# ScalarE issues the y scratch stores of the tap and Gram stage on its own DMA queue

**Profile.** One profiled execution on the slowest core, in us unless ns is written; L12 is line 12 of the kernel. 1 busy time (PEld: TensorE's weight loads), 2 busy tenths in 40 slices (PEclk: granted clock), 3 DMA queues, 4 the chain that ended last, 5 costly groups with the idle time before them and its releaser, 6 DMA issues. The chain is left out here.

```text
span 5973.3 us, 264369 instructions
## 1 busy us (share of the span) xinstructions
PE 5170.1 (87%) x107186; PEld 4340.5 (73%) x107186; DVE 3755.0 (63%) x7968; ACT 2913.6 (49%) x6260; POOL 1678.5 (28%) x1682
## 2 busy tenths in 40 slices
PE   0799989888998899888989898989998899978887
PEld 0577767777777777776777677767777777867777
DVE  6665666566656766576656665666567665555655
ACT  0453445344544445344534453445444453467777
POOL 7102620064005600361017300740056003811111
PEclk9899999999999999999999999999999999988988
DMA  5898889887997899788978798889977996699998
GB/s 158 214 254 217 228 218 254 213 222 207 253 240 208 212 238 252 203 216 227 254 206 232 206 255 217 225 212 241 251 205 213 235 250 177 173 275 294 307 295 263
DMA packets 1677458, 1377.17 MB, mean 231 GB/s; under 512 B 1295776, under 2 KB 1474800, under 8 KB 1657200
## 3 DMA queue, kind: packets, MB, share of 16 engines
q1 hardware_dynamic: 1651184, 1266.80, 79.2%
q0 software_dynamic: 25600, 100.67, 5.9%
HBM read 819.34 MB, written 547.90 MB: 229 GB/s over the span
## 5 line engine op out<-in xcount | busy, mean ns | idle before, releaser
L895 PE MATMUL bank<-bands,space 128*128 128x48 f16 x76032 | 2120.0, 184 | 262.3 <-issue 170.3
L895 PEld LDWEIGHTS bank<-bands,space 128*128 128x128 f16 x76032 | 2058.9, 98 | 337.3 <-issue 203.5
L1233 DVE TENSOR_TENSOR space<-bank,space 128x512 f16<-128x512 f32 (+1 forms) x1280 | 810.3, 639 | 610.0 <-ACT space L719 606.4
L719 ACT ACTIVATE space<-bank 128x512 f16<-128x512 f32 (+1 forms) x1280 | 716.9, 560 | 824.8 <-PE bank L880 435.2
L735 ACT ACTIVATE rows_sp<-bank 128x384 f16<-128x384 f32 (+1 forms) x1056 | 497.6, 481 | 914.4 <-PE bank L895 910.2
L1248 DVE TENSOR_TENSOR rows_sp<-bank,rows_sp 128x384 f16<-128x384 f32 (+1 forms) x1056 | 556.4, 544 | 597.3 <-ACT rows_sp L735 590.1
L672 POOL MEMSET space<- 128x384 f32 x8 | 3.3, 418 | 2991.6 <-DVE m L1335 2991.6
L880 PE MATMUL bank<-xa_hi,w 128*128 (+1 forms) x2048 | 629.7, 389 | 100.3 <-DVE xb L1226 69.8
L1618 ACT ACTIVATE mixed_out<-bank,shift,t_sd 128x128 f32<-128x128 f32 x1536 | 556.6, 474 | 172.3 <-PE bank L1600 128.9
L880 PE MATMUL bank<-xb,w 128*128 (+1 forms) x2048 | 625.9, 388 | 3.5 <-issue 3.5
L955 PE MATMUL bank<-m,rows_sp 128*128 128x192 f16 x5120 | 590.1, 249 | 24.7 <-DVE space L1268 16.6
(11 more groups left out here) (154 smaller groups left out, 8438.8 us busy)
## 6 DMA issues: line engine op xcount, KB each, us to landing
y_scratch<-space SPq DMA_DIRECT2D x768, 288.0 KB, 7.6
space<-y_scratch SPq DMA_DIRECT2D x176, 864.0 KB, 6.6
space<-y_scratch SPq DMA_DIRECT2D x88, 1728.0 KB, 7.8
space<-yv_scratch SPq DMA_DIRECT2D x176, 864.0 KB, 4.6
stage<-in_x SPq DMA_DIRECT2D x480, 256.0 KB, 4.2
zin<-z_scratch SPq DMA_DIRECT2D x64, 1536.0 KB, 7.7
out<-mixed_out POOLq DMA_DIRECT2D x64, 1536.0 KB, 9.1
z_scratch<-space SPq DMA_DIRECT2D x168, 576.0 KB, 5.2
```

The lines of the kernel that those rows point to most:

```text
L719: nc.scalar.activation(slab[:, :, 0, 1:1 + W], rows(bank[:, 0:nr * W]), ACT.Copy).then_inc(y_hi, 1)
L895: last = nc.tensor.matmul(bank[:, i * BAND:i * BAND + nr * TC], tile[:, g_in + i, dx:dx + W], bands[:, w_low, g_band + i, dx, 0:nr * TC], ...
L1233: nc.vector.tensor_tensor(slab[:, :, 1, 1:1 + W], rows(bank[:, 0:nr * W]), slab[:, :, 0, 1:1 + W], ALU.subtract).then_inc(y_split, 1)
```

**Old kernel.**

| | before |
|---|---|
| time, median of 3 runs (lowest to highest) | 5969.12 us (5960.76 to 5972.48) |
| time of the profiled execution | 5974.93 us |
| its span | 5973.3 us |
| mean granted TensorE clock | 0.952 |
| TensorE matmul busy | 5170.1 us (87%) |
| VectorE busy | 3755.0 us (63%) |
| ScalarE busy | 2913.6 us (49%) |
| DMA queue 1, share of 16 engines | 79.2% |
| y stores issued by SyncE | 768 of 288.0 KB, median 7.6 us from issue to landing |

**Computes.**

```python
# layer 0: channel attention
qkv = einsum('bchw,oc->bohw', groupnorm(x), w_qkv)              # 1x1 convolution, 192 -> 576 channels
qkv = conv(qkv, w_dw, 3x3, padding='SAME', groups=3 * 192)      # depthwise
q, k, v = split(qkv); q, k = l2norm(q), l2norm(k)               # rows of 128 * 128 pixels, 4 heads of 48 channels
attn = softmax(einsum('bhcn,bhdn->bhcd', q, k) * temperature)
x = x + einsum('bchw,oc->bohw', einsum('bhcd,bhdn->bhcn', attn, v), w_proj)
# layer 1: each channel convolved along the width, kernel wrapped round and as wide as the image
x = x + conv(concat([g, g[..., :-1]], -1), kernel, groups=192) + bias      # g = groupnorm(x)
```

**Change tried.** The body of `store_y` becomes `store_units(engine, b, slot)`, shared by two engines. In the stage for v and ahead of the first image SyncE still calls it at the same places. In the turns of the q and k stage SyncE no longer issues the stores; ScalarE does, on its own queue, between its other work: the store of block j-1 after the high half of block j, and that of the last block after one tap bank of the next tile part (in the third quad of a turn: at once).

```diff
+        def store_units(engine, b, slot):
+            for n, t, _, slab, stored, _ in slot:
+                c0, c1 = BLOCKS[t]
+                engine.wait_ge(y_split, 3 + unit(b, n, t) + 1)
...
+                if c1 - c0 == P:
+                    engine.dma_start(dst, slab).then_inc(stored, 16)
...
@@ SyncE, q_turn
-                store_y(b, q_slot(it, 0, late))
                 q_refill(b, u, 0, late, ahead)
...
                     load_tile(b, it + 1, 0, rows_for(it, 0))
-                store_y(b, q_slot(it, 1, late))
                 q_refill(b, u, 1, late, ahead)
...
-                store_y(b, q_slot(it, 2, late))
                 q_refill(b, u, 2, late, ahead)
                 if not final:
                     load_tile(b, it + 1, 1, rows_for(it, 1))
@@ ScalarE
+            def q_step(b, slot, at):
+
+                for j in range(3):
+                    y_high(b, slot[j:j + 1])
+                    if j:
+                        store_units(act, b, slot[j - 1:j])
+                    if at:
+                        normalise_hi(b, at, range(j, j + 1))
+                y_high(b, slot[3:])
+                return slot[2:]
@@ ScalarE, q_turn
-                step(b, q_slot(it, 0, late), b, q_norm(u, 0, late))
-                tile_high(b, it, 0, range(3, BANKS_T))
-                step(b, q_slot(it, 1, late), b, q_norm(u, 1, late))
-                tile_high(b, it, 1, range(0, BANKS_T))
+                made = q_step(b, q_slot(it, 0, late), q_norm(u, 0, late))
+                tile_high(b, it, 0, range(3, 4))
+                store_units(act, b, made)
+                tile_high(b, it, 0, range(4, BANKS_T))
+                made = q_step(b, q_slot(it, 1, late), q_norm(u, 1, late))
+                tile_high(b, it, 1, range(0, 1))
+                store_units(act, b, made)
+                tile_high(b, it, 1, range(1, BANKS_T))
                 if late and it == MAIN:
                     for t in range(NV):
                         act.wait_ge(y_stored[t], 16 + (b + 1) * LOADS * 16)
                         settled(act)
-                step(b, q_slot(it, 2, late), b, q_norm(u, 2, late))
+                store_units(act, b, q_step(b, q_slot(it, 2, late), q_norm(u, 2, late)))
```

More of the change, by code:

```diff
@@ L346, in conv_kernel @@
         ZERO_STORES = 2 * (B + 1)
+        def store_units(engine, b, slot):
+            for n, t, _, slab, stored, _ in slot:
+                c0, c1 = BLOCKS[t]
+                engine.wait_ge(y_split, 3 + unit(b, n, t) + 1)
+                first_row = n * LOAD_ROWS + 1
+                if c0 < QK:
+                    dst = y_dram[bass.ds(first_row, LOAD_ROWS), :, c0:c1, :].rearrange("r s p w -> p r s w")
+                else:
+                    dst = yv_dram[bass.ds(b, 1), bass.ds(first_row, LOAD_ROWS), :, c0 - QK:c1 - QK, :]\
+                        .rearrange("b r s p w -> p (b r) s w")
+                if c1 - c0 == P:
+                    engine.dma_start(dst, slab).then_inc(stored, 16)
+                else:
+                    for half in range(2):
+                        engine.dma_start(dst[:, half * HALF:(half + 1) * HALF],
+                                     slab[half * CB:(half + 1) * CB])\
+                            .then_inc(stored, 16)
         block = layer0_block.enter_context(nc.Block())
@@ L419, in after_stats @@
                 settled(sp)
[L421 to L437, removed]
             def rows_stored(b, quads):
@@ L535, in v_main @@
                 store_z(b, *before(it, 0), PAIRS_T)
-                store_y(b, v_units(u, 0))
+                store_units(sp, b, v_units(u, 0))
                 load_values(b, it + 1, 1, *values_for(u, 1))
@@ L542, in v_main @@
                     v_refill(b, u, 2)
-                store_y(b, v_units(u, 1))
+                store_units(sp, b, v_units(u, 1))
                 if ahead and last:
@@ L554, in v_open @@
                 units = v_units(u, 1)
-                store_y(b, units[0:2])
+                store_units(sp, b, units[0:2])
                 if ahead:
                     v_refill(b, u, 1)
-                store_y(b, units[2:3])
+                store_units(sp, b, units[2:3])
                 store_z(b, 0, 0, PAIRS_T)
@@ L577, in v_late @@
                             load_tile(b + 1, 0, 0, 2, range(s, s + 1))
-                        store_y(b + 1, ahead_units(it, s))
+                        store_units(sp, b + 1, ahead_units(it, s))
                         refill_norm(b + 1, (it - MAIN) * 2 + s + 1)
@@ L609, in _ @@
             for n in range(EARLY_Q):
-                store_y(0, [q_unit(n, t, None) for t in range(NQ)])
+                store_units(sp, 0, [q_unit(n, t, None) for t in range(NQ)])
                 after_norm(0, n + 1)
```

**Outcome.** Run time stayed within half a per cent, up by 0.42%.

| | before | after |
|---|---|---|
| time, median of 11 runs each (lowest to highest) | 5964.04 us (5949.20 to 5976.46) | 5990.44 us (5981.56 to 6004.13) |
| time of the profiled execution | 5974.93 us | 5987.19 us |
| its span | 5973.3 us | 5985.5 us |
| mean granted TensorE clock | 0.952 | 0.957 |
| layer 0, from the first tap matmul to the first matmul of layer 1 | 5063.0 us | 5078.9 us |

The change makes the kernel slower: the ratio is 1.0042, with a 95% interval of 1.0031 to 1.0054, about 25 us. The two profiled executions differ by 12 us, less than the medians, since layer 1, which the change doesn't touch, was 8 us shorter in the second (724.3 and 716.4 us). So single traces are used here for what happens where, and the timed ratios for how much it costs.

A forecast was written before the change was run, and what follows sets the result against it. TensorE (262.5 of 280 us busy) and the DMA engines (share 0.99) were taken as nearly full. Landing 1.5 to 2 us sooner minus 1.1 leaves 0.4 to 0.9; 0.5 us times 88 is 44 us, to 5925 us, between 5840 and 6040.

The forecast's parts named there:

- The stage was judged by its ordinary turns: q and k stage: 0.5 us gained per turn, times 88 turns (11 in each of 8 images), gives 44 us.
- Stores land sooner on a queue of their own: Ordinary turn: a store no longer behind SyncE's 1,728 KB load lands 1.5 to 2 us sooner, at the load's expense.
- The prediction's reason for leaving out an earlier issue: SyncE's y stores: the store was issued at once when its data were ready, so earlier issue isn't the gain.
- a sooner landing gives TensorE 0.5 us a turn: TensorE's wait for tap bank evacuation, about 1.0 us a turn: 0.5 us of it goes, 44 us over 88 turns.
- ScalarE pays 0.4 us per issue: ScalarE: 0.416 us an issue, two between the slab's release and the next tap evacuation, 0.8 us.
- The 0.3 us by which the first store was to start later: First store of a turn: starts about 0.3 us later on ScalarE, since it stands behind the next evacuation.
- The other side, as told: q and k stage: DMA engines limit, stores land no sooner, ScalarE pays 1.1 us a turn; about 97 us, 6066 us; slower: 0.35.

**Why the prediction was wrong.**

The prediction was 5925 us, 44 us faster; measured were about 25 us more, a ratio of 1.0042 (1.0031 to 1.0054). The time lies within the stated range of 5840 to 6040 us, on the other side of the kernel before.

**The main cause of the outcome** is six stores per image, those of the last four v blocks that the q and k stage makes. With only these on ScalarE and all others on SyncE the kernel took 1.0040 times the time before (1.0026 to 1.0055); with all of the change but these it took 0.9977 times (0.9961 to 0.9992). Two of them, the halves of a 64-channel block, take ScalarE 1.29 to 2.17 us just ahead of the last evacuation of the stage (0.62 us each at the least, the rest is a hold in the issue). That evacuation comes late, VectorE reaches its copy of the Gram matrix late, and TensorE, which has nothing else to do there, waits 1.85 to 2.60 us in seven of the eight images instead of 0.9 us. The clock is then at 1.2 GHz for 3.4 us where it stayed at 2.4 GHz before, and some of the later stretches at 1.2 GHz are longer. Over eight images the opening of the v stage (from the last Gram matmul to the first output matmul) takes 28.8 us more; idle time there grew by 10.1 us, and the time lost to the half clock by 20.4 us. That the six stores bring the loss is shown by the two runs. That half of it or more comes through the clock is read from single traces, and no run held the clock fixed: the kernel before and the three others that were no slower lost 25.6 to 32.4 us to the clock in the eight openings, the three slower ones 42.6 to 47.5 us.

**The stage was judged by its ordinary turns.** This is the step that failed. The prediction took nine turns in the middle of the stage and multiplied one turn's balance by 88. The last two are of another kind: they store blocks of v, of which each one with 64 channels goes in two half stores, and the last turn ends in a chain from ScalarE over VectorE to TensorE with no other work to fill it. In the middle of the stage a store that took 2.97 us to issue (the third of each turn's first quad) was absorbed: with the change in the nine ordinary turns alone the ratio was 0.9989 (0.9975 to 1.0004). Issues of 1.3 to 2.2 us at the end weren't.

**Stores land sooner on a queue of their own.** This was right in kind. The prediction said 1.5 to 2 us for the store that stood behind the 1,728 KB load. That store, the first of a turn, landed 8.1 us after its issue before and 7.0 us after (medians of 72), so 1.1 us sooner; over all stores of q and k blocks the median fell from 7.6 to 6.8 us. ScalarE's wait for landed stores fell by more, from 305.6 to 99.4 us in the whole trace, 2.3 us a turn. The prediction's reason for leaving out an earlier issue, that a store was issued at once when its data were ready, held for the first quad of a turn only. The first store of the second quad stood behind two 864 KB loads in SyncE's order and was issued 2.80 us after VectorE had written its data (median of 72); on ScalarE it's 0.19 us, and it landed 3.7 us after its data, where it had been 10.4 us. By the Trainium skill ("DMA: Bandwidth & Descriptors", section "Issuing engines are not separate DMA queues"), DMAs of all issuers run on the same 16 engines and interleave, and a second issuer saves only the time that it takes to start them. The trace agrees in part: the rate stayed at 247 GB/s (249 before), and the second quad's store did start sooner; but the store that had been issued at once also landed 1.1 us sooner, when it no longer shared a queue with the 1,728 KB load.

**That a sooner landing gives TensorE 0.5 us a turn.** Over-sized. TensorE's wait for the split tap banks went from 75.2 to 70.8 us in the whole trace, 0.05 us a turn. The wait of ScalarE turned into a hold: ahead of its tap evacuations it stood for 226.7 us in 75 long ones, where there were none. All turns together, without the six stores, gained 0.23% (0.08% to 0.39%), about 13 us, or 0.15 us a turn. So the forecast of 44 us would have missed without the six stores as well.

**That ScalarE pays 0.4 us per issue.** The usual issue took 0.378 us, so the price was right for the usual full store, and it hardly counted: ScalarE has idle time in the turns. The 0.3 us by which the first store was to start later didn't show: it was issued 0.19 us after its data in both kernels. But 0.4 us was the median of issues that differ by their place. The third store of a turn's first quad took 3.66 us on average on SyncE already, and 2.97 us on ScalarE. For the half stores, which the prediction didn't price, it was 0.62 us and more, and it counted. With a 16-byte DMA (0.215 us) in the place of each store, and the stores still on SyncE, the ratio was 0.9999 (0.9983 to 1.0016).

**The other side, as told.** The strongest way to a slower kernel was named as a full DMA system, stores landing no sooner and ScalarE held in an issue for up to 4.8 us "now and then", 97 us in all, to 6066 us, which lies outside the stated range. The hold came (up to 4.4 us), but in nearly every turn and at the end of the stage, and the trace of the kernel before had it as regularly on SyncE (73 of 80 turns); the stores did land sooner, and the DMA share fell from 0.99 to 0.89. So the mechanism was half seen, and its place wasn't.

**What stays open** is why an issue is held beyond its usual time, and how much of the loss at the end is due to the holds and how much to the plain 0.62 us issues. In the image with the shortest wait of the seven (1.85 us) the pair before the last evacuation took 1.42 us, nearly without a hold, and the clock fell there too; so the plain issues are enough for the fall. It also stays open why the step from the tenth turn to the last takes 242 to 249 us over eight images in the three kernels where ScalarE stores in the tenth turn, and 261 to 275 us in the four others. No run varied the number of pieces of a store or the distance from SyncE's large load.

**What to carry to other kernels.**

An issue moved to an engine that also evacuates PSUM is paid not by its usual 0.4 us but by what it takes at the place where nothing can hide it: look at the last stores ahead of a change of stage first, and leave those on the idle queue. An issue's median hides its place: sort the issues by their place in the turn before you price them. When a change repeats over many turns, don't multiply the middle turn by their number; line up the first and the last turn too. A wait that is a microsecond or two longer at such a seam can cost more than itself, if the clock falls behind it.

**What the runs showed of the hardware.**

- The same DMA instruction (288 KB, 0.378 us as a rule) held ScalarE for up to 4.4 us in the kernel after, and the activations behind it waited (3.96 us in the turn shown). In the kernel before, SyncE was held for up to 4.8 us in a stretch of nine turns, with no evacuation behind it.
- After a TensorE wait of 1.65 to 2.72 us for the copy of the Gram matrix the granted clock was at 1.2 GHz for 3.4 us a moment later. This held in all 21 images with so long a wait, seven in each of three kernels: ScalarE issuing all stores of the stage, only those of the last two turns, only the last six. After waits of 0.86 to 1.39 us at the same place there was no such stretch. The Trainium skill ("TensorE: Matmul & The Clock Gate", section "HAM oscillation — how this bites in real kernels") tells of the same thing in a kernel whose matmul bursts are parted by DMA waits: the clock falls in each wait and the next burst begins slow. The traces here agree in kind; the waits that the Trainium skill tells of are about 3 to 5 us, and here the clock fell behind waits of 1.65 to 2.72 us.
- The order of stretches at either clock was nearly the same in each image of one kernel (in four of eight images of the kernel after: 3.4 us at half clock, 10.2 us at full, then 13.7 us at half), so it's no noise of one image; but the later stretch at half clock had 3.4, 6.8, 10.2 or 13.7 us even between kernels that were equally fast.
